# The last stage of a graph network kernel: other distances between the engines' steps, another way to compute the bias, and another way to spread the norm's factors

### What does this kernel compute?

```python
x = _layernorm(x + _L0_gnn_ref(x, W, b, edge_index), axis=-1)            # x1 in the kernel
# inside _L1_gnn_ref(x1, ...): attention over the edges gives a message per node
out = out @ Wo.T + bo
out = node_feat + out
mean = out.mean(axis=0)                                                  # over all nodes
var = jnp.mean(jnp.square(out - mean), axis=0)
out = (out - mean) * jax.lax.rsqrt(var + EPS) * gamma + beta             # a batch norm
# and around it
x = _layernorm(x + out, axis=-1)                                         # (y - m) / sqrt(v + eps) by row
```

### What was edited?

In `finish_stage` only:

- The distances: ScalarE takes roots 10 steps behind the copy (it was 8) and does the final scaling 12 behind (11); POOL adds 4 steps behind its gather (5); VectorE takes statistics 3 steps behind the scaling of u (2) and the reciprocal and bias 6 behind (5).
- The bias of a pair is computed by two `tensor_scalar` operations of 128x1 with a per-partition scalar, where one `scalar_tensor_tensor` of 128x2 did it.
- The factors are split into high and low parts while they are still 128x4. The scale is spread by VectorE (high) and ScalarE (low, four 128x128 operations) and by two F32R products. The shift's high part is spread by ScalarE (four 128x128) as a diagonal and its low part, turned upside down by a small product with a mirrored identity, as a diagonal the other way; VectorE adds both (four 128x128), and the F32R product in the loop sums over the partitions as before.

```diff
@@ finish_stage: distances and buffers @@
-    PAIR, NORM = 8, 11
+    PAIR, NORM = 10, 12
+    ADD = 4
-        spread = sb(ctx, "fin_spread", [P, 2, K, P])
...
+        hi = sb(ctx, "fin_factor_hi", [P, 2, K], F32R)
+        lo = sb(ctx, "fin_factor_lo", [P, 2, K])
+        lo_turned = sb(ctx, "fin_shift_lo_turned", [P, K])
+        mirror = sb(ctx, "fin_mirror", [P, P])
...
@@ POOL @@
+                nc.gpsimd.affine_select(out=mirror[:], in_=g.ones[:], compare_op=ALU.is_equal, fill=0.0, base=1 - P, pattern=[[1, P]], channel_multiplier=1).then_inc(mirrored, 1)
-                for k in range(NT + 5):
+                for k in range(NT + ADD):
...
-                    j = k - 5
+                    j = k - ADD
@@ TensorE, ahead of its loop @@
-                for i in range(2):
-                    pe.wait_ge(spread_ok, i + 1)
-                    pe.matmul(ps[1 + i][:], g.ones[:], spread[:, i, :, :].rearrange("p k n -> p (k n)"), start=True, stop=True).then_inc(wide_ok, 1)
-                pe.wait_ge(coef_ok, 1)
+                pe.wait_ge(split_ok, 3)
+                pe.wait_ge(rows_ok, K)
+                pe.matmul(scale[:], ones_r[:], scale_hi[:].rearrange("p k n -> p (k n)"), start=True, stop=False)
+                pe.matmul(scale[:], ones_r[:], scale_lo[:].rearrange("p k n -> p (k n)"), start=False, stop=True).then_inc(wide_ok, 1)
+                pe.wait_ge(mirrored, 1)
+                pe.wait_ge(split_ok, 5)
+                pe.matmul(ps[2][:, 0:K], mirror[:], lo[:, 1, :], start=True, stop=True).then_inc(mirrored, 1)
+                pe.wait_ge(shift_ok, K)
@@ ScalarE @@
                 nc.scalar.activation(var[:], var[:], ACT.Sqrt, bias=g.eps[:]).then_inc(std_ok, 1)
+                act.wait_ge(split_ok, 2)
+                for k in range(K):
+                    nc.scalar.activation(scale_lo[:, k, :], g.ident[:], ACT.Copy, scale=lo[:, 0, k:k + 1]).then_inc(rows_ok, 1)
+                act.wait_ge(split_ok, 4)
+                for k in range(K):
+                    nc.scalar.activation(shift_hi[:, k, :], g.ident[:], ACT.Copy, scale=hi[:, 1, k:k + 1].bitcast(F32)).then_inc(rows_ok, 1)
...
-                        act.wait_ge(scale_ok, 2 * (j // 2) + 2)
+                        act.wait_ge(scale_ok, 3 * (j // 2) + 2 + j % 2)
@@ VectorE, ahead of its loop @@
-                v.tensor_tensor(spread[:, 0, :, :], diagonal, factor[:, 0, :].unsqueeze(2).to_broadcast([P, K, P]), ALU.mult).then_inc(spread_ok, 1)
+                v.tensor_copy(hi[:, 0, :], factor[:, 0, :]).then_inc(split_ok, 1)
+                dve.wait_ge(split_ok, 1)
+                v.tensor_tensor(lo[:, 0, :], factor[:, 0, :], hi[:, 0, :].bitcast(F32), ALU.subtract).then_inc(split_ok, 1)
+                v.tensor_tensor(scale_hi[:], g.ident[:].unsqueeze(1).to_broadcast([P, K, P]),
+                                hi[:, 0, :].bitcast(F32).unsqueeze(2).to_broadcast([P, K, P]), ALU.mult).then_inc(split_ok, 1)
...
-                v.tensor_tensor(spread[:, 1, :, :], diagonal, factor[:, 1, :].unsqueeze(2).to_broadcast([P, K, P]), ALU.mult).then_inc(spread_ok, 1)
-                dve.wait_ge(wide_ok, 2)
-                then(v.tensor_copy(shift_hi[:], ps[2][:]))
-                then(v.tensor_tensor(shift_lo[:], ps[2][:], shift_hi[:].bitcast(F32), ALU.subtract))
...
-                then(v.tensor_scalar(hi_row[:], shift_hi[:].bitcast(F32), g.ident[:, 0:1], None, ALU.mult))
-                v.scalar_tensor_tensor(shift[:], shift_lo[:].bitcast(F32), g.ident[:, 1:2], hi_row[:], ALU.mult, ALU.add).then_inc(coef_ok, 1)
+                v.tensor_copy(hi[:, 1, :], factor[:, 1, :]).then_inc(split_ok, 1)
+                dve.wait_ge(split_ok, 4)
+                v.tensor_tensor(lo[:, 1, :], factor[:, 1, :], hi[:, 1, :].bitcast(F32), ALU.subtract).then_inc(split_ok, 1)
+                dve.wait_ge(mirrored, 2)
+                v.tensor_copy(lo_turned[:], ps[2][:, 0:K]).then_inc(split_ok, 1)
+                dve.wait_ge(split_ok, 6)
+                for k in range(K):
+                    dve.wait_ge(rows_ok, K + k + 1)
+                    v.scalar_tensor_tensor(shift[:, k, :], mirror[:], lo_turned[:, k:k + 1], shift_hi[:, k, :], ALU.mult, ALU.add).then_inc(shift_ok, 1)
+                dve.wait_ge(wide_ok, 1)
@@ VectorE, its loop @@
-                for k in range(NT + 6):
+                for k in range(NT + 7):
...
-                    done = k - 5
+                    done = k - 6
...
-                    j = k - 2
+                    j = k - 3
...
-                        dve.wait_ge(scale_ok, 2 * (done // 2) + 1)
-                        v.scalar_tensor_tensor(bias[:, m:m + n, :], mv[:, m:m + n, 0:1], -1.0, rstd[:, m:m + n, :], ALU.mult, ALU.mult).then_inc(scale_ok, 1)
+                        dve.wait_ge(scale_ok, done // 2 + done // 2 * 2 + 1)
+                        for i in range(m, m + n):
+                            v.tensor_scalar(bias[:, i, :], mv[:, i, 0:1], rstd[:, i, :], -1.0, ALU.mult, ALU.mult).then_inc(scale_ok, 1)
```

More of the change, by code:

```diff
@@ L1536, in finish_stage @@
         factor = sb(ctx, "fin_factor", [P, 2, K])
-        spread = sb(ctx, "fin_spread", [P, 2, K, P])
[L1538 to L1541, removed]
+        hi = sb(ctx, "fin_factor_hi", [P, 2, K], F32R)
+        lo = sb(ctx, "fin_factor_lo", [P, 2, K])
+        lo_turned = sb(ctx, "fin_shift_lo_turned", [P, K])
+        mirror = sb(ctx, "fin_mirror", [P, P])
+        scale_hi = sb(ctx, "fin_scale_hi", [P, K, P], F32R)
+        scale_lo = sb(ctx, "fin_scale_lo", [P, K, P], F32R)
+        shift_hi = sb(ctx, "fin_shift_hi", [P, K, P])
+        shift = sb(ctx, "fin_shift", [P, K, P], F32R)
         ones_r = sb(ctx, "fin_ones", [P, P], F32R)
@@ L1574, in finish_stage @@
         const_in = g.const_in
-        u_ok, sums_ok, tot_ok, var_ok, std_ok, spread_ok, wide_ok, coef_ok = (sem(n) for n in (
-            "fin_x_copied", "fin_sums", "fin_totals", "fin_var_ok", "fin_std", "fin_spread_ok", "fin_wide", "fin_coef"))
+        u_ok, sums_ok, tot_ok, var_ok, std_ok, mirrored = (sem(n) for n in (
+            "fin_x_copied", "fin_sums", "fin_totals", "fin_var_ok", "fin_std", "fin_mirrored"))
+        split_ok, rows_ok, wide_ok, shift_ok = (sem(n) for n in (
+            "fin_factors_split", "fin_rows_spread", "fin_scale_in_psum", "fin_shift_ok"))
         u_in = g.sum_in + g.ea_in
@@ L1632, in _ @@
                 mm.then_inc(tot_ok, 1)
-                for i in range(2):
-                    pe.wait_ge(spread_ok, i + 1)
-                    pe.matmul(ps[1 + i][:], g.ones[:], spread[:, i, :, :].rearrange("p k n -> p (k n)"), start=True, stop=True).then_inc(wide_ok, 1)
-                pe.wait_ge(coef_ok, 1)
+                pe.wait_ge(split_ok, 3)
[6 more added lines that the diff above has]
+                pe.wait_ge(shift_ok, K)
                 for j in range(NT):
                     wait(pe, norm_ok, j - 6)
-                    pe.matmul(bank(j), ones_r[:], shift[:], start=True, stop=False)
+                    pe.matmul(bank(j), ones_r[:], shift[:].rearrange("p k n -> p (k n)"), start=True, stop=False)
                     if by_pool(j):
@@ L1704, in _ @@
                 then(v.tensor_tensor(factor[:, 0, :], var[:], consts[:, 1, :], ALU.mult))
-                diagonal = g.ident[:].unsqueeze(1).to_broadcast([P, K, P])
-                v.tensor_tensor(spread[:, 0, :, :], diagonal, factor[:, 0, :].unsqueeze(2).to_broadcast([P, K, P]), ALU.mult).then_inc(spread_ok, 1)
+                v.tensor_copy(hi[:, 0, :], factor[:, 0, :]).then_inc(split_ok, 1)
[3 more added lines that the diff above has]
+                                hi[:, 0, :].bitcast(F32).unsqueeze(2).to_broadcast([P, K, P]), ALU.mult).then_inc(split_ok, 1)
                 then(v.tensor_tensor(mean[:], mean[:], factor[:, 0, :], ALU.mult))
                 then(v.tensor_tensor(factor[:, 1, :], mean[:], consts[:, 2, :], ALU.add))
-                v.tensor_tensor(spread[:, 1, :, :], diagonal, factor[:, 1, :].unsqueeze(2).to_broadcast([P, K, P]), ALU.mult).then_inc(spread_ok, 1)
-                dve.wait_ge(wide_ok, 2)
-                then(v.tensor_copy(shift_hi[:], ps[2][:]))
-                then(v.tensor_tensor(shift_lo[:], ps[2][:], shift_hi[:].bitcast(F32), ALU.subtract))
-                then(v.tensor_scalar(hi_row[:], shift_hi[:].bitcast(F32), g.ident[:, 0:1], None, ALU.mult))
-                v.scalar_tensor_tensor(shift[:], shift_lo[:].bitcast(F32), g.ident[:, 1:2], hi_row[:], ALU.mult, ALU.add).then_inc(coef_ok, 1)
-                for k in range(NT + 6):
+                v.tensor_copy(hi[:, 1, :], factor[:, 1, :]).then_inc(split_ok, 1)
[9 more added lines that the diff above has]
+                for k in range(NT + 7):
                     j = k
```

### What does the profiler show before the change?

How to read it: one execution, slowest core, us unless ns; L and a number is a source line. 1 busy time by engine, 2 the same in 40 slices (tenths; PEclk the granted TensorE clock), 3 DMA queues, 4 the chain that set the end, 5 groups by cost and what they waited for, 6 DMA issues and landing times. The chain is left out here.

```text
span 1473.6 us, 25052 instructions
## 1 busy us (share of the span) xinstructions
PE 1344.1 (91%) x7880; PEld 1135.2 (77%) x7880; DVE 1106.2 (75%) x1971; ACT 599.2 (41%) x1119; POOL 843.7 (57%) x809
## 2 busy tenths in 40 slices
PE   1899987999999949999999999999999998778877
PEld 1799986887777739999999999999999997433333
DVE  5466545888888713778888888888888888777776
ACT  1477652555555512233222332222233221445565
POOL 2777715666666533555555555555555555656664
PEclk8799997999999969999999999999999999689998
DMA  3799845666666441444444444444444437398544
GB/s 121 227 315 317 269 178 186 222 220 221 216 221 221 155 164 33 127 129 130 130 135 136 134 135 135 138 138 135 140 138 145 136 100 259 123 304 274 190 147 158
DMA packets 122537, 257.90 MB, mean 175 GB/s; under 512 B 20820, under 2 KB 21268, under 8 KB 122355
## 3 DMA queue, kind: packets, MB, share of 16 engines
q1 hardware_dynamic: 92018, 175.83, 37.2%
q0 software_dynamic: 29920, 80.38, 17.5%
q10 hardware_dynamic: 544, 1.05, 0.2%
HBM read 197.18 MB, written 73.60 MB: 184 GB/s over the span
## 5 line engine op out<-in xcount | busy, mean ns | idle before, releaser
L174 PE MATMUL pse<-w_lo,w_hi 128*128 128x256 f32 (+1 forms) x1440 | 465.4, 323 | 1.4 <-DVE w_lo L1174 1.4
L175 PE MATMUL pse<-w_hi,w_lo 128*128 128x256 f32 (+1 forms) x1440 | 461.0, 320 | 0.0
L176 PE MATMUL pse<-w_hi 128*128 128x256 f32 (+1 forms) x1440 | 460.9, 320 | 0.0
L174 PEld LDWEIGHTS pse<-w_lo,w_hi 128*128 128x128 f32 x1440 | 276.5, 192 | 22.3 <-issue 1.9
L176 PEld LDWEIGHTS pse<-w_hi 128*128 128x128 f32 x1440 | 276.2, 192 | 19.7
L175 PEld LDWEIGHTS pse<-w_hi,w_lo 128*128 128x128 f32 x1440 | 276.6, 192 | 18.5
L711 POOL TENSOR_TENSOR node_y<-node_z,node_x 128x512 f32<-128x512 f32 x79 | 102.1, 1292 | 101.7 <-issue 80.2
L1011 POOL TENSOR_TENSOR acc_x<-acc_x,node_rows 128x512 f32<-128x512 f32 x72 | 116.8, 1622 | 51.8 <-DMA node_rows<-x_table 47.5
L174 PE MATMUL psn<-w_lo,agg_hi 128*128 128x512 f32 x316 | 125.8, 398 | 0.0
L175 PE MATMUL psn<-w_hi,agg_lo 128*128 128x512 f32 x316 | 125.7, 398 | 0.0
L176 PE MATMUL psn<-w_hi,agg_hi 128*128 128x512 f32 x316 | 125.7, 398 | 0.0
(11 more groups left out here) (248 smaller groups left out, 2906.7 us busy)
## 6 DMA issues: line engine op xcount, KB each, us to landing
node_x<-in_x SPq DMA_DIRECT2D x79, 256.0 KB, 2.7
x_table<-node_x SPq DMA_DIRECT2D x79, 256.0 KB, 2.0
node_rows<-x_table SPq DMA_DIRECT2D x79, 256.0 KB, 6.9
coef_all<-coef_table SPq DMA_DIRECT2D x38, 512.0 KB, 7.3
edge_part<-part SPq DMA_DIRECT2D x20, 512.0 KB, 4.4
sum_table<-sums SPq DMA_DIRECT2D x40, 256.0 KB, 5.0
part_in<-edge_part SPq DMA_DIRECT2D x20, 512.0 KB
out_dram<-rows_over_w_lo SPq DMA_DIRECT2D x40, 256.0 KB, 2.4
```

The costliest lines, as they stand in the source:

```text
L174: pe.matmul(to, left[0], right[1], start=first, stop=False)
L175: pe.matmul(to, left[1], right[0], start=False, stop=False)
L176: return pe.matmul(to, left[0], right[0], start=False, stop=last)
```

### What were the times without the change?

| | |
|---|---|
| median of 3 runs | 1473.63 us (1471.92 to 1473.71) |
| the profiled execution's own time | 1475.3 us |
| its span in the profile | 1473.6 us |
| PE busy | 1344.1 us (91%) |
| DVE busy | 1106.2 us (75%) |
| POOL busy | 843.7 us (57%) |
| ACT busy | 599.2 us (41%) |
| last stage | from 1278.6 us (its first transfer) to the end of the span |

### What happened to the run time?

The kernel now needs 2.2% less time.

The kernel after takes 1439.54 us (median of 8 runs, 1438.24 to 1444.41), the one before 1473.10 (8 runs, 1471.64 to 1473.71): ratio 0.9777, 95% interval 0.9766 to 0.9789. That is 33.6 us faster; 26.6 were forecast. 1439.5 lies inside the range of 1433 to 1461, and just outside the narrower 1440 to 1454 that the forecast's own mechanism was given. The profiled execution took 1441.64 us, its span 1439.9 (before: 1475.3 and 1473.6).

A forecast was written before the change was run, and what follows sets the result against it. A loop through several engines, none full, was taken to bound the kernel. Terms -2.5, -1.5, -22.4 and -0.5, in all -26.9, took the profiled 1475.3 to 1448.4, or 1447 for the median; range 1433 to 1461, own range 1440 to 1454.

The forecast's parts named there:

- rival C: In the loop: POOL's floor of 14.0 us for 8 tiles holds everywhere, 31.4 us off, total 1436; chance 0.11.
- The turn of 6.39 us for 3 tiles: In the loop before: addition of tile 30 to that of 33 through several engines, 2.13 us a tile, setting the pace.
- Bias free of the stall: On VectorE: two 128x1 operations not held by POOL's addition, never above 0.3 us; 20.1 us of VectorE time removed.
- Rival D: On VectorE: the stall stays in the new bias form, late octets (8 tiles) of 15.4 us, total 1451; chance 0.06.
- ACT's final scalings no longer waiting for the bias: On ACT in the loop: a sign expected in the profile after the change; no size given.
- Start, -2.5: Ahead of the loop, root to first scaled tile: 8.0 us before, a gain of 2.5 from the new factors.
- First scaling to addition of tile 9, -1.5: First stretch of the loop: 20.2 us before, 1.5 less, as ruled by full queues and a low clock.
- Eight octets, -22.4: Loop, additions of tiles 9 to 73: 143.4 us becomes 121.0, three early octets at 16.0 and five at 14.6.
- End, -0.5: After the loop: one final scaling less stands behind the last sum, 0.5 us off.
- B: In the loop: only the stalls leave, 13.4 + 2.5 us off, an unseen hand-over keeps the pace; 1458, chance 0.22.
- E: In the loop: no change, the banks' loop holds 17.9 us an octet, only the start gains; 1471, chance 0.06.
- F: In the early loop: additions wait for gather landings, making the kernel slower; 1481 at a landing of 15 us; chance 0.05.

The follow-up runs named there:

- (2): The kernel before with only POOL's addition put 4 steps behind its gather instead of 5, bias still one operation on the pair: 1452.31 us, ratio 0.9864.
- 3: The kernel after with the bias put back to one scalar_tensor_tensor on the pair: 1443.33 us, ratio 0.9796.
- (1): The kernel before with only the bias of a pair done by two tensor_scalar of 128x1: 1457.80 us, ratio 0.9907.
- a_split_loads: The kernel after with the loop's x1 loads issued tile by tile (256 KB), each behind a store, instead of 1 MB at once: 1435.04 us, ratio 0.9735.
- b_add4: Kernel name of the run (2), the kernel before with POOL's addition 4 steps behind its gather instead of 5: 1452.31 us, ratio 0.9864.
- a_old_distances: The kernel after with the old distances on ScalarE (8, 11) and VectorE (2, 5), all else new: 1439.64 us, ratio 0.9775.
- a_again: The kernel after, unchanged, measured again as the anchor for the runs with split loads: 1440.31 us, ratio 0.9765.

### Why was the prediction right, and where it was not?

The mechanism and the direction were right; the sum was 7 us short. Every term but the end came out larger than forecast: start 0.2, first stretch 3.0, octets 2.6, the end 0.4 less, and 1.4 of the two profiles' difference lie ahead of the root, where nothing was changed. The wide range held the result because it took in rival C.

- **The bound of before** (a loop through several engines, no engine full): right. A changed distance on POOL alone gave 19.9 us (2), and in after the waits of the earlier trace rows fell to 2.8 and 1.4 us.
- **The turn of 6.39 us for 3 tiles:** right as a turn, wrong as the pace. It was the longest of three unequal ones and held no stall (table under 2). That all loops are open after the change held all the same: the 10.5 an octet worked out from this turn leaves 3.5 to POOL's 14.0.
- **Bias free of the stall:** right; never above 214 ns in after, also inside additions:

```profile
L1758 DVE TENSOR_SCALAR fin_bias<-fin_mv,fin_rstd x79: 194/201/214, 1300.1 to 1436.0; 128x1 f32<-128x1 f32 x79
```

  By the Trainium skill's "SBUF — State Buffer", section "Who interferes with whom", a VectorE instruction with two SBUF inputs contends with a POOL instruction that reads SBUF: with that the trace agrees (the pair form was held up to 1792 ns in 3). That `tensor_scalar` may be caught as well does not show for 128x1. Rival D was thus refuted, and its sum was too high too: with the stall in, 15.4 an octet was worked out and 13.94 measured, VectorE with its holds being busy for 13.38 and not 15.1.
- **ACT's final scalings no longer waiting for the bias:** wrong. They still do, 38 times and 29.8 us in all (two rows of the waits of after), where it was 62.5 us before:

```profile
ACT rows_over_w_hi L1676 <- DVE fin_bias L1735: 35.2, 18, 3.1
...
ACT rows_over_w_lo L1676 <- DVE fin_bias L1735: 27.3, 20, 3.8
```

  It costs nothing in the late octets, which stand on POOL's steps.
- **Start, -2.5:** 2.7. The eight ACT operations took 2.54 us in two groups, the 0.32 a piece that was taken. First scaling came at 1288.44, with a root 1.4 earlier than in before.
- **First scaling to addition of tile 9, -1.5:** 4.5, the term that was mis-sized most. It was taken as a stretch "ruled by full queues and a low clock", but it is an octet like the others: 18.8 before, 16.6 without stalls (1), 16.2 with the new gather distance (2), 14.3 after. The new factors have no part in it (15.72 us from first scaling to tile 9 with the old ones).
- **Eight octets, -22.4:** 25.0, in two errors. The late ones were taken at POOL's 14.0 and 0.6 for mutual waits; they stand at 13.95, and the 0.6 was not there. Three early ones at 16.0 were four of 14.95, 16.42, 14.63 and 16.66, 15.7 on the mean. The reason behind the 16.0 was half right: landings do hold VectorE, but the price by amount (15.6 an octet at a full DMA share) fell with `a_split_loads`, 14.0 at a share of 1.03. It took 279 GB/s at a share of 0.87 for 321 at a full one, and 336 to 363 were moved. (The landing loop at 6.5 us comes to 14.0, not 13.9; nothing hung on it.)
- **End, -0.5:** 0.1. One final scaling less did not show there.
- **The rivals:** B's price for the stalls alone (13.4) was met (14.4), but the change took away more than the stalls. C, POOL's floor everywhere, was nearest on the total, and is what the kernel does once the loads are split. The measured time lies between C's 1436 and the forecast. E and F did not happen, though F's mechanism did, for four octets at 0.7 to 2.7 us each.

Left open: which piece makes the turns 5.74 and 4.44 in `b_add4`, and why the new ACT and VectorE distances go with longer early octets in after's profile (16.4 and 16.7) than in `a_old_distances` (14.8 to 15.2); the times do not differ.

### What carries over to other kernels?

Take a loop apart turn by turn before you multiply one turn: unequal turns hide where a stall sits. An engine whose queue alternates two kinds of work has a floor that is the sum of its start-to-start distances; count it (here 5 x 1.31 + 3 x 2.47 = 14.0), since a loop that is opened falls right onto it, and small edits then stop adding up. Where small gathers on the path share the DMA engines with prefetches, try split prefetches, sent out one by one, before you doubt their amount.

### What did the hardware show that was not expected?

- A `scalar_tensor_tensor` of 128x2 was held until POOL's addition ended: in before, each of the 17 that ran beside an addition ended 0.02 to 0.04 us behind it, and the 17 that ran beside a gather alone took 0.14 us. One that starts ahead of the addition's record was held too: 1.99 us from 1371.64, while the record runs from 1372.32 to 1373.60, right behind a gather's.
- The DMA share stayed at 0.98 to 1.03 over 42 us with octets of 13.95 to 14.09 when loads came as 256 KB, one by one, while 1 MB loads at 0.77 to 0.98 cost up to 2.7 us an octet.
- Of the eight octets of after, the granted clock fell to a mean of 0.90 in the two in which PE had waited once for some 2.5 us, and stood at 1.00 in the six others; in the split kernel's octets it stayed at 1.00. In `a_again`, where PE's waits for a bank were 2.0 us at the longest, it stayed at 1.00 too.
